# Seven expert tiles taken from the first 24 attention tiles and run on one weight lane between the parts of the last routing

## The edit

Seven of the 39 first-choice tiles are taken from the first 24 attention tiles alone (six groups of four). They hold only full tiles: the count of each expert less 127 goes through the same list-making. Their table is made at the end of the attention (`part` 0), before the last two groups are ranked. Their rows come from a second copy of the first 24 tiles in HBM, `r1h_hbm`, and their gates from `gath`. All seven run in a row on lane 0. The table of the other 32 tiles (`part` 1) leaves these slots out and is made while the first tiles run, as are the last three `pe_inv`. After the seven tiles the lanes take turns 1, 2, 0; in the second pass 2, 1, 0 in place of 0, 1, 2. The first weights of lanes 1 and 2 are gathered at tiles 2 and 4. The rings of k and v have 5 buffers in place of 6.

```diff
+HG = 6
+HJ = 4 * HG
+HEAD = 7
+MAIN = (HEAD, HEAD + 11, HEAD + 22, NP)
+PARTS = ((0, HEAD), (HEAD, NP - HEAD), (NP, NP))
-KR = 6
+KR = 5
...
-    turns = [0, 1, 0, 1, 2] + [0, 1, 2] * (LANE - 3) + [0, 2, 1, 2]
+    turns = [1, 2, 0] * 10 + [1, 0]
+    order, before = [(0, t, t - 1 if t else None) for t in range(HEAD)], [HEAD - 1, None, None]
...
-        for lane in (0, 1, 2):
+        for lane in (2, 1, 0):
...
     def x_gather(g, s):
+        if s == HEAD:
+            for i in range(3):
+                g.wait_ge(st_rn[i], 16 * ((NT // 2 + 2 - i) // 3))
+            g.wait_ge(st_gt, 16)
+            g.wait_ge(d_xi, 2)
...
+        early = s < HEAD
+        rows, gates = (r1h_hbm, gath) if early else (r1n_hbm, gatd)
+        idx, bnd = (xh_u, bnd_h) if early else (xi_u, bnd_t)
...
     def gpsimd_program(g):
...
         for i in range(3):
-            g.wait_ge(st_rn[i], 16 * ((NT // 2 + 2 - i) // 3))
-        g.wait_ge(st_gt, 16)
+            g.wait_ge(st_rh[i], 16 * (HJ // 6))
+        g.wait_ge(st_gh, 16)
         g.wait_ge(pf, 32)
-        g.wait_ge(d_wi, 1)
-        w_gather(g, lane_first[0], False)
-        w_gather(g, lane_first[0], True)
-        w_gather(g, lane_first[1], False)
         g.wait_ge(d_xi, 1)
         for s in range(4):
             x_gather(g, s)
-        w_gather(g, lane_first[1], True)
+        g.wait_ge(d_wi, 1)
+        w_gather(g, 0, False)
+        w_gather(g, 0, True)
         for s in range(NS):
...
-            if s == 1:
-                w_gather(g, lane_first[2], False)
-                w_gather(g, lane_first[2], True)
+            if s in (2, 4):
+                g.wait_ge(d_wi, 2)
+                w_gather(g, lane_first[s // 2], False)
+                w_gather(g, lane_first[s // 2], True)
...
     def tensor_program(pe):
-        for a in range(NT + 9):
+        for a in range(NT + 4):
...
+            if a == NT + 2:
+                pe_pick(pe, 0)
+                pe.wait_ge(d_xi, 1)
...
-        pe_pick(pe, 0)
+        pe_inv(pe, 2 * HG)
         pe_xg_tr(pe, 0)
+        pe_rank(pe, NG - 1)
         pe_xg_tr(pe, 1)
         pe_h(pe, 0)
-        pe.wait_ge(d_xi, 1)
-        pe_inv(pe, 2 * NG - 1)
+        pe_inv(pe, 2 * HG + 1)
         for s in range(NS):
-            if s == 5:
+            if s == 1:
+                pe_inv(pe, 2 * HG + 2)
+            if s == 2:
                 pe_pick(pe, 1)
+            if s == 4:
+                pe.wait_ge(d_xi, 2)
+                pe_inv(pe, 2 * HG + 3)
+            if s == 11:
+                pe_pick(pe, 2)
             pe_ffn(pe, s)
...
     def vector_program(v):
...
-        for j in range(NT + 6):
+        for j in range(NT + 1):
...
+            if j == NT:
+                dve_counts(v, 0)
+                dve_tabs(v, 0)
...
-        dve_counts(v, 0)
-        dve_acc(v, 2 * NG - 2)
-        dve_tabs(v, 0)
         dve_index(v, 0)
-        dve_onehot(v, 2 * NG - 1)
+        dve_acc(v, 2 * HG - 1)
+        dve_onehot(v, 2 * HG)
+        dve_top2(v, NG - 1)
+        dve_acc(v, 2 * HG)
         dve_xg(v, 0)
         dve_xg(v, 1)
+        dve_onehot(v, 2 * HG + 1)
+        dve_slots(v, NG - 1)
...
+            if s == 0:
+                dve_counts(v, 1)
+            if s == 1:
+                dve_acc(v, 2 * HG + 2)
+                dve_tabs(v, 1)
+            if s == 2:
+                dve_index(v, 1)
+                dve_onehot(v, 2 * HG + 3)
+            if s == 4:
+                dve_acc(v, 2 * HG + 3)
```

More of the change, by code:

```diff
@@ L38, in tile_order @@
 def tile_order():
-    turns = [0, 1, 0, 1, 2] + [0, 1, 2] * (LANE - 3) + [0, 2, 1, 2]
-    left = [LANE] * NL
-    order, before = [], [None] * NL
+    turns = [1, 2, 0] * 10 + [1, 0]
+    done = list(MAIN)
+    order, before = [(0, t, t - 1 if t else None) for t in range(HEAD)], [HEAD - 1, None, None]
     for lane in turns:
[L44 to L48, removed]
+        t = done[lane]
+        done[lane] += 1
+        order.append((lane, t, before[lane]))
+        before[lane] = t
     for i in range(LANE):
-        for lane in (0, 1, 2):
+        for lane in (2, 1, 0):
             t = NP + lane * LANE + LANE - 1 - i
@@ L84, in build_program @@
     r1n_hbm = nc.dram_tensor("r1n_hbm", [T, D], BF16, kind="Internal").ap()
+    r1h_hbm = nc.dram_tensor("r1h_hbm", [128 * HJ, D], BF16, kind="Internal").ap()
+    r1h_pj = r1h_hbm.rearrange("(p j) d -> p j d", j=HJ)
+    gath = nc.dram_tensor("gath", [128 * HJ, 2], F32, kind="Internal").ap()
     r1n_pj = r1n_hbm.rearrange("(p j) d -> p j d", j=NT)
@@ L126, in build_program @@
     nc.const_aps.register(F32, LN_EPS, cst_eps)
-    m12 = sb("m12", [128, NT * 16], F32)
+    m12 = sb("m12", [128, 64], F32)
     gts = sb("gts", [128, 2 * NT], F32)
@@ L137, in build_program @@
     e_t = sb("e_t", [128, 2 * NP], F32)
+    n16h = sb("n16h", [128, 8], F32)
+    xh_u = sb("xhidx_u", [128, HEAD], U32)
+    tabs = sb("tabs", [128, 2 * 256], BF16)
+    pt = ExitStack()
+    tab_u = sbufs(pt)("tab_u", [128, 2 * 256], U32)
+    pt.close()
+    tb1 = sb("tb1", [128, 2 * 256], F32)
+    tl_e = sb("tl_e", [128, 8], F32)
+    ct_e = sb("ct_e", [128, 8], F32)
+    on_e = sb("on_e", [128, 8], F32)
+    bp_e = sb("bp_e", [128, 8], F32)
+    lo_e = sb("lo_e", [128, 8], F32)
+    rm_e = sb("rm_e", [128, 8], F32)
+    el = sb("el", [128, 2], F32)
+    bs_e = sb("bs_e", [128, 8], F32)
+    rb = sb("rb", [128, 16], F32)
+    rn = sb("rn", [128, 16], F32)
+    rl = sb("rl", [128, 16], F32)
+    rv = sb("rv", [128, 16], F32)
+    pick = sb("pick", [128, 2 * NP], BF16)
+    at = sb("at", [128, 3 * NP], F32)
+    bt = sb("bt", [128, NP], F32)
+    same = sb("same", [128, NP], F32)
     w1s = [sb("w1_l0", [128, NCH * 1024], BF16)]
@@ L196, in build_program @@
         w2s.append(sb(f"w2_l{i}", [128, NCH * 1024], BF16))
[L197 to L212, removed]
     xg = sb("xg", [128, XG * 1024], BF16)
@@ L260, in build_program @@
     st_rn = sems("st_rn", 3)
+    st_rh = sems("st_rh", 3)
+    st_gh = sem("st_gh")
     d_ab = sem("d_ab")
@@ L282, in build_program @@
     bnd_w = st.enter_context(nc.gpsimd.register("bnd_w"))
+    bnd_h = st.enter_context(nc.gpsimd.register("bnd_h"))
     bnd_t = st.enter_context(nc.gpsimd.register("bnd_t"))
@@ L381, in x_gather @@
                 g.wait_ge(o_ev, 2 * use_o["y", s - XG] + 2)
-        g.indirect_dma_start(out=c1024(xg, s % XG), out_offset=None, in_=r1n_hbm[:, :],
-                             in_offset=rows_of(xi_u, s), bounds_check=bnd_t,
+        early = s < HEAD
+        rows, gates = (r1h_hbm, gath) if early else (r1n_hbm, gatd)
+        idx, bnd = (xh_u, bnd_h) if early else (xi_u, bnd_t)
+        g.indirect_dma_start(out=c1024(xg, s % XG), out_offset=None, in_=rows[:, :],
+                             in_offset=rows_of(idx, s), bounds_check=bnd,
                              oob_is_err=True).then_inc(ld_xg[s % XG], 16)
         if s < NP:
-            g.indirect_dma_start(out=gt[:, (s % XG) * 2:(s % XG) * 2 + 2], out_offset=None, in_=gatd[:, :],
-                                 in_offset=rows_of(xi_u, s), bounds_check=bnd_t,
+            g.indirect_dma_start(out=gt[:, (s % XG) * 2:(s % XG) * 2 + 2], out_offset=None, in_=gates[:, :],
+                                 in_offset=rows_of(idx, s), bounds_check=bnd,
                                  oob_is_err=True).then_inc(ld_gt[s % XG], 16)
@@ L423, in gpsimd_program @@
         g.reg_mov(bnd_t, T - 1)
+        g.reg_mov(bnd_h, 128 * HJ - 1)
         g.reg_mov(bnd_w, E * 128 - 1)
@@ L464, in gpsimd_program @@
             x_gather(g, s)
-        w_gather(g, lane_first[1], True)
+        g.wait_ge(d_wi, 1)
+        w_gather(g, 0, False)
+        w_gather(g, 0, True)
         for s in range(NS):
             if s in lane_next:
-                if order[lane_next[s]][1] >= NP:
-                    g.wait_ge(d_wi, 2)
+                t = order[lane_next[s]][1]
+                g.wait_ge(d_wi, 1 if t < HEAD else 2 if t < NP else 3)
                 g.wait_ge(j_mm, GA + 2 * s + 2)
@@ L509, in sync_program @@
                          ).then_inc(st_rn[m % 3], 16)
+            if m < HJ // 2:
+                sp.dma_start(out=r1h_pj[:, 2 * m:2 * m + 2, :],
+                             in_=r1n[:, (m % 3) * 2048:(m % 3 + 1) * 2048].rearrange("p (j d) -> p j d", d=D)
+                             ).then_inc(st_rh[m % 3], 16)
+            if m == NT // 2 - 2:
+                sp.wait_ge(d_gt, HG)
+                sp.dma_start(out=gath.rearrange("(p j) k -> p (j k)", j=HJ),
+                             in_=gts[:, 0:2 * HJ]).then_inc(st_gh, 16)
         sp.wait_ge(d_gt, NG)
@@ L679, in pe_rank, with pe_pick @@
         pe.matmul(pr[:, 32:48], ones, macc[:, 64:80], start=True, stop=True).then_inc(k_mm, 1)
[L681 to L684, removed]
+    def pe_pick(pe, part):
+        n = PARTS[part][1]
+        pe.wait_ge(d_pick, part + 1)
+        pe.wait_ge(d_tab, part + 1)
+        pe.wait_ge(d_ps, NG - 1 if part == 0 else NG)
+        pe.wait_ge(d_acc, (2 * HG - 1, 2 * NG - 1, 2 * NG)[part])
```

(131 more changed lines are left out.)

2 lines of the change are left out of this document (1 added, 1 removed).

## What the kernel has to compute

```python
xp = x @ Wp.T + bp
q = (xp @ Wq.T + bq) * scale; k = xp @ Wk.T + bk; v = xp @ Wv.T + bv
# each token attends to itself and its two neighbours (circular), 16 heads of 64
x = layernorm(x + softmax_over_3(q, k, v) @ Wo.T + bo)
probs = sigmoid(x @ router_w.T)                 # 8 experts
top_w, sel = top_k(probs, 2); top_w = top_w / (top_w.sum(-1) + 1e-20)
h = x @ W1[e]; y = square(relu(h)) @ W2[e]      # 1024 -> 1024 -> 1024 per expert
out = layernorm(x + sum over the two chosen e of top_w[e] * y[e])
```

## Where the time went without the edit

| what | before |
|---|---|
| time, median of 3 runs | 1530.9 us (1526.58 to 1569.95) |
| the profiled execution's own time, and its span | 1510.31 us, 1508.7 us (core 1, the slowest of 1461.3 to 1508.7) |
| TensorE busy | 1335.3 us, 89% of the span |
| VectorE busy | 795.0 us, 53% |
| ScalarE busy | 545.7 us, 36% |
| GpSimd busy | 461.8 us, 31% |
| first and second products of the experts, 1248 matmuls each | 287.6 and 290.3 us |
| DMA | 209.39 MB, mean 139 GB/s |

### Profiler output for the unedited kernel

The page is one execution under the profiler, slowest core; times in us unless marked ns, Lnnn a source line. Parts: engine busy times, 40 slices in busy tenths (PEclk is TensorE's granted clock), DMA queues, the critical chain, the costliest instruction groups (busy, mean ns, idle before and its releaser), DMA issues.

```text
span 1508.7 us, 24291 instructions; the slowest of 8 cores (1461.3 to 1508.7 us)
## 1 busy us (share of the span) xinstructions
PE 1335.3 (89%) x7940; PEld 668.1 (44%) x7940; DVE 795.0 (53%) x1629; ACT 545.7 (36%) x905; POOL 461.8 (31%) x490
## 2 busy tenths in 40 slices
PE   4997999999999999999646799999999999997994
PEld 1433445454545454545323345445444444543442
DVE  0111177888887878787852333333333555553453
ACT  0221345454444444444311122222222444543443
POOL 2000101111000000000005466656565565664551
PEclk8998999999999999999857899999999999998998
DMA  9670899998667675500006766665756568669652
GB/s 139 99 115 1 95 178 124 113 127 115 86 80 96 81 91 75 95 15 15 15 16 209 230 207 204 191 198 139 244 160 216 164 132 326 190 196 297 232 161 84
DMA packets 75684, 209.39 MB, mean 139 GB/s; under 512 B 26918, under 2 KB 27174, under 8 KB 71212
## 3 DMA queue, kind: packets, MB, share of 16 engines
q0 software_dynamic: 72528, 195.14, 58.4%
q1 hardware_dynamic: 3036, 12.70, 3.0%
HBM read 479.05 MB, written 82.95 MB: 372 GB/s over the span
## 4 chain that ended last, share of the span: by engine, by line
PE 60%; DVE 12%; issue 7%; another core or an unknown queue 6%; DMA 6%; DVEq 3%; POOL 3%; ACT 3%; ACTq 0%; POOLq 0%
PE ps_j L602 18%; PE ps_j L709 12%; PE ps_o L731 10%; PE ps_o L627 5%; PE ps_j L547 3%; DVE scores L954 3%; PE ps_o L547 2%; DMA w_l<-w1b,widx_u 2%; DMA wx<-wqt 2%; PE ps_j L599 1%; PE ps_tb L719 1%; DMA w_l<-w2b,widx_u 1%; DVE prod L949 1%; PE ps_ta L697 1%
## 5 line engine op out<-in xcount | busy, mean ns | idle before, releaser
L731 PE MATMUL ps_o<-w_l,aT 128*128 128x512 bf16 x1248 | 290.3, 386 | 20.2 <-DMA w_l<-w2b,widx_u 7.1
L709 PE MATMUL ps_j<-w_l,xgT 128*128 128x512 bf16 x1248 | 287.6, 384 | 15.9 <-DVE xgT L1177 9.3
L731 PEld LDWEIGHTS ps_o<-w_l,aT 128*128 128x128 bf16 x1248 | 120.4, 99 | 157.8 <-issue 33.6
L709 PEld LDWEIGHTS ps_j<-w_l,xgT 128*128 128x128 bf16 x1248 | 119.4, 99 | 152.6 <-issue 26.8
L852 ACT COPY aT<-ps_tb 128x1024 bf16<-128x1024 bf16 x78 | 78.9, 1011 | 245.4 <-PE ps_tb L719 178.3
L1186 DVE TENSOR_TENSOR a_sb<-hr 128x512 bf16<-128x512 bf16 x156 | 66.3, 430 | 187.8 <-ACT hr L846 162.0
L846 ACT ACTIVATE hr<-ps_j 128x512 bf16<-128x512 f32 x156 | 92.1, 598 | 201.4 <-PE ps_j L709 148.2
L417 POOL DMA_INDIRECT w_l<-w1b,widx_u x78 | 80.5, 1032 | 226.5 <-DVE widx_u L1154 166.3
L602 PE MATMUL ps_j<-ck,xT 128*128 128x512 bf16 x544 | 134.6, 392 | 0.0
L417 POOL DMA_INDIRECT w_l<-w2b,widx_u x78 | 77.5, 994 | 160.7 <-PE ps_o L731 125.1
L627 PE MATMUL ps_o<-wo,mixT 128*128 128x512 bf16 x512 | 125.0, 388 | 0.0
(11 more groups left out here) (181 smaller groups left out, 1789.8 us busy)
## 6 DMA issues: line engine op xcount, KB each, us to landing
w1b<-w POOLq DMA_DIRECT2D x32, 512.0 KB, 21.9
w2b<-w POOLq DMA_DIRECT2D x32, 512.0 KB, 21.4
x_r<-xs POOLq DMA_DIRECT2D x16, 512.0 KB, 15.4
r1n_hbm<-r1n SPq DMA_DIRECT2D x16, 512.0 KB, 13.6
wp_sb<-wp POOLq DMA_DIRECT2D x4, 512.0 KB, 16.6
wx<-wqt POOLq DMA_DIRECT2D x4, 512.0 KB, 18.9
wx<-wkt POOLq DMA_DIRECT2D x1, 2048.0 KB, 39.6
wx<-wvt POOLq DMA_DIRECT2D x1, 2048.0 KB, 18.3
```

The source lines that it names most:

```text
L709: mm = pe.matmul(pj[n % 3], xt[:, kc * 128:(kc + 1) * 128], w1s[lane][:, kc * 1024 + hf * 512:kc * 1024 + hf * 512 + 512], start=(kc == 0) ...
L731: mm = pe.matmul(c512(po, hf), at_[:, kc * 128:(kc + 1) * 128], w2s[lane][:, kc * 1024 + hf * 512:kc * 1024 + hf * 512 + 512], start=(kc = ...
```

## A guess before measuring

TensorE was taken as the bound on both sides. The early stretch, 780 + 7 x 7.9 + 2 x 15 + some 8, ended at about 873 us against 885, 12 us gained: forecast 1517 us, range 1488 to 1545.

## Measured

The edit cost 1.4% of the run time.

The changed kernel takes 1546.92 us (median of 7 runs) against 1525.97 us for the kernel before: a ratio of 1.0135, 95% interval 1.0091 to 1.018. It is slower by about 20 us. Its profiled execution took 1551.98 us with a span of 1549.9 us on core 5; the slowest core before was core 1 with 1508.7 us.

The account below looks back on a forecast made before the run.

Parts of the forecast that it names:

- The early table can be ready when the last output projections end, 28 us earlier: At the handover from attention to experts: first expert product at about 780 us in place of about 808 us.
- A change of expert on the one lane: In the seven early tiles: two or three reloads of w1 and w2, little covered, at 10 to 20 us each.
- the sum of the early stretch: From first product to seventh tile's end: tiles, two expert changes and remaining routing, ending at about 873 us against 885.
- 7 x 7.9: Seven early tiles at 7.9 us each, the distance of two first products in the old trace.
- slow case: First loads of lanes 1 and 2 queue ahead of lane 0's reloads, added loads stall main pass: about 1565 us, chance 0.12.
- The 12 us of gain: At the end of the seven early tiles: about 873 us against about 885 us in the old trace.
- Outside this stretch a few loads are added: After the early tiles: the main table meets the first experts again, adding a few loads; no time was given.
- the shorter rings and the second row copy hide: In the attention: both should cost no time, because TensorE bounds it.

## Afterwards

### Why the prediction was wrong

The main cause of the outcome: the seven early tiles start while weights are still missing, and bring more loads of their own. The way from the attention's end to the eviction of the tenth tile is 141.3 us before the change and 163.4 us after it, though the first product comes 24.5 us sooner. Up to that tile a core loads 7.0 blocks of 2 MB before and 11.5 after (means, counted in the DMA records). On core 5 the DMA engines moved 22.5 MB from 800 to 880 us at a share of 0.89, against 17.0 MB at 0.67 before, and TensorE was busy for 50.1 us of these 80 against 69.4.

- "The early table can be ready when the last output projections end, 28 us earlier": right. 24.5 us, at 21.0 us after the attention's end in place of 45.5.
- A change of expert on the one lane was to cost 10 to 20 us, two or three times: the mechanism was right, the size a little high. Every core has two changes. With lane 0's reloads left out (the gathers of the next expert's weights into the same buffers), and nothing else, the way to the tenth tile falls by 17.6 us, 8.8 us for a change, and the kernel takes 1503.96 us, the same as before the change.
- The step that failed is the sum of the early stretch, 7 x 7.9 + 2 x 15 + 8 = 93 us from the first product to the end of the seventh tile; it measured 114 us. It had no term for the first weights of lanes 1 and 2, 8 MB that the other two lanes need at the eighth and ninth tile. The prediction had them only in its slow case, as a queue ahead of lane 0's reloads. Before the change lane 1's first load went out in the idle stretch, at 793 us on core 5, and lane 2's at 825; now they stand behind the third and the fifth early tile in GpSimd's order, and go out at 807 and 845 us. With the reloads out, six tiles take 85.5 us when these loads run beside them and 66.5 us when they are sent only at the seventh tile: 19 us (11 us beside the reloads). Sent late they cost as much again at the eighth and ninth tile, since the way to the tenth tile stays at 147.5 us (145.8 with the loads sent earlier).
- The same sum set a bare 7 x 7.9 = 55 us for the tiles against the old trace's 77 us (808 to 885), which held waits and the time from the last tile's first product to its second. By like measure, first product to the eviction of the seventh tile, the kernel before takes 72 us. The 12 us of gain come in part from this unlike comparison.
- So the earlier start is worth 24.5 us only if the weights keep up. With the reloads out, the first loads and the threaded routing eat it whole: 145.8 against 141.3 us. The reloads are the loss on top.
- Another queue does not help. With the first loads of lanes 1 and 2 sent by SyncE's queue, the way is 166.2 us, against 163.4, and the kernel takes 1529.2 us, 1.0173 of the kernel before it ran beside. The Trainium skill, "DMA: Bandwidth & Descriptors", section "Issuing engines are not separate DMA queues", says that transfers started by different engines run on the same 16 DMA engines and interleave; this trace agrees: with the reloads out as well, TensorE waited 16.09 us for a gather that brings no weights while another queue's 4 MB passed.
- The amount alone is not it either. With lane 0's reloads left out, core 5's DMA engines were at 0.60 from 800 to 880 us, below the 0.67 before the change, and TensorE was still busy for only 55.6 us. Its longest wait there, 12.0 us, is for a gather that brings no weights, issued at 845.3 us behind lane 2's 4 MB of 838.8 and 840.1 us. It counts which loads stand ahead of a tile's own gather, and with all seven tiles on one lane TensorE has no other tile to take.
- "Outside this stretch a few loads are added": right in number, wrong in that they were to cost little. The new cut of the lanes brings weight loads to the turn between the passes, ahead of the last scatters for which the first accumulator gather waits: 21.1 us in place of 12.3. With these loads left out, 2.75 in the mean, the turn takes 13.6 us. The sum had nothing for it. The main pass (227.8 us against 230.8) and the second (326.1 against 331.1) took no harm; why they are a little shorter is open.
- That the shorter rings and the second row copy hide: right. The attention ends at 761.6 us with the change and 761.5 before; with the rings alone at 761.7.
- The clock, for which the sum had no term: TensorE's gaps in the early tiles cost more than their length. On core 5 first products after a weight wait of 4.6 to 8.9 us took 5.0 to 6.6 us in place of 3.6, with the clock granted at 0.5, the lower of the two levels, for a part of the time (0.74 in the mean from 820 to 840 us):

```profile
832.40 6.24 PE L744 MATMUL ps_j<-w_l,xgT 128*128 128x512 bf16 x16 [8.88 <-DMA w_l<-w1b,widx_u]
...
865.92 6.55 PE L744 MATMUL ps_j<-w_l,xgT 128*128 128x512 bf16 x16 [8.04 <-DMA w_l<-w1b,widx_u]
...
877.24 3.62 PE L744 MATMUL ps_j<-w_l,xgT 128*128 128x512 bf16 x16
```

- The range (1488 to 1545 us) missed the 1546.92 us by 2 us only; what failed is the direction, 1517 us forecast against 1530.9 before. The terms add up for the mean core: -24.5 + 46.7 + 8.8 - 3.0 - 5.0 = 23 us, from 1477 to 1500 us. How much of it the slowest core shows varies: some 20 us in the first measurement, some 7 us on the chip of the second profile (1512.67 and 1513.71 us against 1503.47 to 1510.65).
- In the first profile of the change 22 us more came from a clock of 0.81 on all cores early in the attention, which a second profile on another chip does not show. Whether the kernel before met it in the first measurement as well is not shown, as there is no profile of it there. Its times suggest so: 1518.68 to 1530.9 us there, 1495.94 to 1511.61 us beside the experiments. So that the time fell just outside the range is in part luck: on the chip of the second profile the same kernel took 1512.67 us, inside it.

### What to carry to other kernels

Before work is moved into an idle stretch, ask what that stretch was carrying: here it hid part of a weight load, and the moved tiles brought four more loads of 2 MB. Price weight changes for the whole stretch and all lanes together, by bytes over the rate of the DMA engines (282 GB/s at a share of 0.89 here, core 5, all cores at work) from the moment when the first load can go out, and not load by load. Then ask which loads stand ahead of each tile's own. Compare like with like: a sum without waits is no match for a stretch read from a trace with its waits. Work on one buffer set that changes its weights every two or three tiles waits for loads at each change; a longer run of one expert, or a second lane for such tiles, might help, which no run here tried.

### What the runs showed of the hardware that was not expected

- A gather whose rows are all out of bounds brings no weights and still completes late while other loads run: with the reloads of the early tiles left out TensorE waited 5.0 and 12.0 us for such gathers behind loads of the same queue, and 16.1 us while 4 MB came by another queue. With no load on the way it waited 1.6 us.
- In one profile of ten all cores had a granted clock of 0.81 at the same time, for most of 71 to 232 us; otherwise, and in the nine others, it was 1.0 or 0.5.
